# A fused alignment and three-layer cross-attention kernel: a new order of products, evictions and leaks within a period

### Which function is being tuned?

```python
# align
scores = hidden @ target.T; attn = softmax(scores); ti = attn @ target
x = tanh(concat(hidden, ti) @ trans_W + trans_b) + hidden
# layer i of 3; q = x, k = v = context in layer 0, q = k = v = enc later
Q, K, V = relu(q @ Wq + bq), relu(k @ Wk + bk), relu(v @ Wv + bv)
scores = where(sum(k, -1) == 0, NEG, Q K^T / sqrt(64))      # per head
attn = softmax(scores) * (sum(q, -1) != 0)
enc = layer_norm(attn @ V + q) * gamma + beta
enc = leaky_relu(enc @ Wff + bff, 0.2) + enc
```

### What was edited?

The step order of a period is rewritten: in periods whose attention is in a later layer both value products come ahead of the second scores; the keys follow the queries; both feed halves stand together, and `back` and `blend` are no longer cut in two and come behind them where no alignment is being closed. The keys' eviction comes ahead of the turns, the second exponentials behind the eviction of the natural layout. The queries are evicted by ScalarE late in the period in place of VectorE early in it. The natural layout is turned into bank 7. GpSimd waits for both leaked halves before it adds.

```diff
         BANK_MIX = 2
-        BANK_NATURAL, BANK_K = 4, 4
+        BANK_K = 4
         BANK_Q, BANK_AL_SCORES = 5, 5
         BANK_V, BANK_ROW = 6, 6
-        BANK_ZT, BANK_AL_TURN = 7, 7
+        BANK_NATURAL, BANK_ZT, BANK_AL_TURN = 7, 7, 7
         BANK_FF = (7, 6)
...
@@ -337,67 +337,60 @@
                         step("center", feed)
                     else:
                         step("values_0", attend)
+                        step("values_1", attend)
                         step("maxes_0", attend)
                         step("spread", feed)
                         step("scores_1", attend)
                         step("exps_0", attend)
-                        step("values_1", attend)
                         step("maxes_1", attend)
                         step("center", feed)
-                        step("exps_1", attend)
                     step("natural", project)
                     step("align_taken", opened_at(k - 1))
                     step("queries", project)
+                    step("keys", project)
 
                 def late():
                     step("natural_out", project)
                     if not few_keys:
+                        step("exps_1", attend)
                         step("values_out", attend)
-                        if closing is None:
-                            step("align_split", opening)
-                    step("queries_out", project)
+                        step("keep", project)
+                    step("keys_out", project)
                     if closing is not None:
                         step("centered", feed)
                     step("align_low", closing)
-                    step("turn_0", attend)
-                    step("turn_1", attend)
-                    step("turn_2", attend)
-                    step("turn_3", attend)
-                    step("keep", project)
-                    step("weights", attend)
-                    step("align_rest", closing)
+                    for j in range(HEADS):
+                        step(f"turn_{j}", attend)
                     step("norm", feed)
                     step("norm_out", feed)
+                    if few_keys:
+                        step("keep", project)
+                    step("align_rest", closing)
                     step("norm_parts", feed)
-                    step("keys", project)
+                    step("weights", attend)
                     step("row", project)
-                    step("keys_out", project)
                     step("row_out", project)
-                    if few_keys or closing is not None:
-                        step("align_split", opening)
+                    step("align_split", opening)
+                    if closing is None:
+                        step("queries_out", project)
                     step("mix", attend)
                     step("mix_out", attend)
                     if closing is not None:
                         step("normed", feed)
-                    step("align_turn", closing)
-                    step("align_turn_out", closing)
-                    step("align_out_0", closing)
-                    step("back_0", attend)
-                    step("blend_0", attend)
-                    if closing is not None:
-                        step("back_1", attend)
-                        step("blend_1", attend)
-                    step("align_out_1", closing)
-                    if k < 3:
-                        step("align_add", closing)
-                    if closing is None:
+                        step("align_turn", closing)
+                        step("align_turn_out", closing)
+                        step("queries_out", project)
+                        step("align_out_0", closing)
+                        step("back", attend)
+                        step("blend", attend)
+                        step("align_out_1", closing)
+                        if k < 3:
+                            step("align_add", closing)
+                        step("align_turned", closing)
+                    else:
                         step("align_parts", opening)
                         step("encode_first", coming)
-                    step("align_turned", closing)
                     step("feed_0", feed)
-                    if closing is None:
-                        step("back_1", attend)
-                        step("blend_1", attend)
                     if feed is not None:
                         step("row_taken", project)
                     step("feed_1", feed)
@@ -405,7 +398,15 @@
                     if closing is not None:
                         step("align_parts", opening)
                         step("encode_first", coming)
-                    step("leak", feed)
+                    through = feed is not None and feed.l == LAYERS - 1
+                    if not through:
+                        step("leak", feed)
+                    if closing is None:
+                        step("back", attend)
+                        step("blend", attend)
+                    if through:
+
+                        step("leak", feed)
                     step("encode", feed)
                     step("align_scores", opening)
                     step("align_probs", opening)
...
             def natural(u):
 
-                pe.wait_ge(kraw_rd, u.n * DT)
+                if not isinstance(u.n, int) or u.n > 2:
+                    pe.wait_ge(u_rd, (u.n - 2) * DT)
...
             def keys(u):
 
-                pe.wait_ge(nat_rd, u.n + 1)
+                pe.wait_ge(kraw_rd, u.n * DT)
                 for m in range(DT):
...
-            def back(u, m):
-                pe.wait_ge(att_rd, u.n * DT + (m + 1))
-                for s in range(ST):
-                    mm = pe.transpose(ps[:, BANK_MIX + m, s * P:(s + 1) * P], att_t[:, m, s * P:(s + 1) * P], ident[:])
-                mm.then_inc(back_mm, 1)
-
-            def back_0(u):
-                back(u, 0)
-
-            def back_1(u):
-                back(u, 1)
+            def back(u):
+                for m in range(DT):
+                    pe.wait_ge(att_rd, u.n * DT + (m + 1))
+                    for s in range(ST):
+                        mm = pe.transpose(ps[:, BANK_MIX + m, s * P:(s + 1) * P], att_t[:, m, s * P:(s + 1) * P], ident[:])
+                    mm.then_inc(back_mm, 1)
 
             def row_taken(u):
...
             def norm(u):
 
-                pe.wait_ge(u_rd, u.n * DT)
+                pe.wait_ge(nat_rd, u.n + 3 if not isinstance(u.n, int) else min(u.n + 3, batches * LAYERS))
+
+                if isinstance(u.n, int) and u.n + 3 > batches * LAYERS:
+                    pe.wait_ge(u_rd, u.n * DT)
                 for s in range(ST):
                     pe.wait_ge(z_rd, u.n * ST + (s + 1))
                     for m in range(DT):
...
+            def queries_out(u):
+                act.wait_ge(q_mm, u.n + 1)
+                for m in range(DT):
+                    ins = act.activation(qt[u.c][:, m, :], bank2(BANK_Q)[:, m, :], ACT.Relu, bias=col(COL_BQ, u.l, m))
+                ins.then_inc(q_rd, 1)
...
                     pool.wait_ge(out_sent, u.stored * 16)
-                for m in range(DT):
-                    pool.wait_ge(ffl_rd, u.n * DT + (m + 1))
+
+                pool.wait_ge(ffl_rd, u.n * DT + DT)
+                for m in range(DT):
                     pool.tensor_tensor((final if last else enc_t[u.c])[:, m, :], ff[:, m, :], ln_t[:, m, :], ALU.add).then_inc(enc_rd, 1)
                 if last:
...
-            def queries_out(u):
-                dve.wait_ge(q_mm, u.n + 1)
-                for m in range(DT):
-                    ins = dve.tensor_scalar(qt[u.c][:, m, :], bank2(BANK_Q)[:, m, :], cols[:, COL_BQ, u.l, m:m + 1], 0.0, ALU.add, ALU.max)
-                ins.then_inc(q_rd, 1)
...
-            def blend(u, m):
+            def blend(u):
                 dve.wait_ge(rscale_rd, u.n + 1)
-                dve.wait_ge(back_mm, u.n * DT + (m + 1))
-                for s in range(ST):
-                    for j in (m, m + 2):
-                        h = HEAD_OF_SLOT[j]
-                        at = s * P + DH * (h % 2)
-                        ins = dve.scalar_tensor_tensor(res[:, s, h * DH:(h + 1) * DH], ps[:, BANK_MIX + m, at:at + DH], rscale[:, s, j:j + 1],
-                                                       enc_n[u.c][:, s, h * DH:(h + 1) * DH], ALU.mult, ALU.add)
-                    if m == DT - 1:
-                        ins.then_inc(res_rd, 1)
-
-            def blend_0(u):
-                blend(u, 0)
-
-            def blend_1(u):
-                blend(u, 1)
+                for m in range(DT):
+                    dve.wait_ge(back_mm, u.n * DT + (m + 1))
+                    for s in range(ST):
+                        for j in (m, m + 2):
+                            h = HEAD_OF_SLOT[j]
+                            at = s * P + DH * (h % 2)
```

(16 more changed lines are left out.)

### What does the profiler show before the change?

The page is one execution under the profiler, slowest core; times in us unless marked ns, Lnnn a source line. Parts: engine busy times, 40 slices in busy tenths (PEclk is TensorE's granted clock), DMA queues, the critical chain, the costliest instruction groups (busy, mean ns, idle before and its releaser), DMA issues.

```text
span 2669.0 us, 72142 instructions
## 1 busy us (share of the span) xinstructions
PE 2628.8 (98%) x21760; PEld 2286.0 (86%) x21760; DVE 2270.7 (85%) x8415; ACT 2047.6 (77%) x7617; POOL 1098.5 (41%) x1540
## 2 busy tenths in 40 slices
PE   7999999999999999999999999999999999999998
PEld 6888888888888888888888888888888888888886
DVE  6888888888888888888888888888888888888887
ACT  4777777777777777777777777777777777777776
POOL 3343434343443434343434444343434344444332
PEclk9999999999999999999999999999999999999999
DMA  3010100000000101000000001010000000000000
GB/s 99 8 32 2 33 6 28 16 18 17 18 27 8 33 1 33 6 28 10 25 17 18 27 8 33 2 33 6 29 6 28 16 18 27 8 20 14 14 2 17
DMA packets 62526, 52.72 MB, mean 20 GB/s; under 512 B 20450, under 2 KB 62114, under 8 KB 62116
## 3 DMA queue, kind: packets, MB, share of 16 engines
q1 hardware_dynamic: 62116, 47.69, 6.0%
HBM read 30.89 MB, written 16.78 MB: 18 GB/s over the span
## 4 chain that ended last, share of the span: by engine, by line
PE 90%; ACT 4%; DVE 3%; issue 1%; POOL 1%; DMA 1%; SPq 0%; POOLq 0%; DVEq 0%; ACTq 0%
PE ps L532 15%; PE ps L534 13%; PE ps L533 12%; PE ps L677 12%; PE ps L711 11%; PE ps L696 10%; PE ps L718 4%; PE ps L737 3%; PE ps L612 3%; PE ps L600 2%; PE ps L632 2%; PE ps L556 2%; ACT prob L847 1%; PE ps L661 1%; PE ps L566 1%
## 5 line engine op out<-in xcount | busy, mean ns | idle before, releaser
L847 ACT ACTIVATE prob<-ps,nmax 128x256 f32<-128x256 f32 (+1 forms) x1536 | 627.2, 431 | 49.3 <-DVE nmax L1043 49.2
L1043 DVE TENSOR_REDUCE nmax<-ps 128x2 f32<-128x512 f32 (+1 forms) x768 | 397.7, 559 | 25.5 <-PE ps L677 17.4
L847 ACT ACTIVATION_READ_ACCUMULATOR prob<-ps,nmax 128x1 f32 x1536 | 327.7, 213 | 0.0
L696 PE MATMUL ps<-ident,prob 128*128 128x128 f32 (+1 forms) x2560 | 318.6, 275 | 5.0 <-ACT prob L847 4.5
L696 PEld LDWEIGHTS ps<-ident,prob 128*128 128x128 f32 (+1 forms) x2560 | 283.8, 142 | 16.8 <-ACT prob L847 9.9
L875 ACT ACTIVATE ff<-ps,cols 128x256 f32<-128x256 f32 x384 | 182.1, 474 | 145.7 <-PE ps L534 138.6
L532 PE MATMUL ps<-ln_hi,w_hi 128*128 128x256 f32 x768 | 249.6, 325 | 2.4 <-DVE ln_lo L1116 2.4
L921 POOL TENSOR_TENSOR kt_a<-kt_raw,keep_row 128x256 f32<-128x256 f32 (+1 forms) x126 | 76.7, 631 | 336.8 <-ACT keep_row L832 336.8
L534 PE MATMUL ps<-ln_hi,w_lo 128*128 128x256 f32 x768 | 215.3, 280 | 0.0
L533 PE MATMUL ps<-ln_lo,w_hi 128*128 128x256 f32 x768 | 215.1, 280 | 0.0
L862 ACT ACTIVATE ln_t<-ps,cols 128x256 f32<-128x256 f32 x384 | 209.4, 639 | 4.8 <-PE ps L737 4.8
(11 more groups left out here) (315 smaller groups left out, 9190.7 us busy)
## 6 DMA issues: line engine op xcount, KB each, us to landing
out_t<-final SPq DMA_DIRECT2D x64, 256.0 KB, 2.2
xt_a<-in_x_t SPq DMA_DIRECT2D x21, 256.0 KB
xt_b<-in_x_t SPq DMA_DIRECT2D x21, 256.0 KB
xt_c<-in_x_t SPq DMA_DIRECT2D x21, 256.0 KB
prob_t<-in_w_qkvf SPq DMA_DIRECT2D x6, 512.0 KB, 4.0
ct_a<-in_ctx_t SPq DMA_DIRECT2D x21, 77.0 KB
cn_a<-in_ctx_n SPq DMA_DIRECT2D x21, 77.0 KB
ct_b<-in_ctx_t SPq DMA_DIRECT2D x21, 77.0 KB
```

Of the source, the lines that this page charges most:

```text
L696: mm = pe.transpose(bank2(j)[0:n, b, s * P:(s + 1) * P], prob[:, s, j, t:t + n], ident[:])
L847: act.activation(prob[:, s, j, 0:n], bank2(2 * s + j // 2)[:, j % 2, 0:n], ACT.Exp, bias=nmax[:, s, j:j + 1], accum_out=p_sum[:, s, j:j + ...
L1043: dve.tensor_reduce(nmax[:, s, 2 * pair:2 * pair + 2], bank2(2 * s + pair)[:, :, 0:n], AX.X, ALU.max, negate=True).then_inc(max_rd, 1)
```

### How fast was the old version?

| | |
|---|---|
| time, median of three | 2672.11 us |
| the profiled execution: its time, its span | 2671.12 us, 2669.0 us |
| TensorE busy (granted clock 0.996 of full speed) | 2628.8 us (98%) |
| VectorE, ScalarE, GpSimd busy | 2270.7 (85%), 2047.6 (77%), 1098.5 (41%) |
| chain that ended last: TensorE, ScalarE, VectorE | 90%, 4%, 3% |
| one period with later layers throughout, first score product (1563.72) to the next (1577.34) | 13.62 us |
| mean of a feed eviction, of a leak, of a maximum over one pair of heads | 474, 473, 559 ns |

### What did the forecast say?

TensorE was taken to bound the kernel, 2628.8 us busy in a span of 2669.0. From 2672 us, 37 were taken off for a shorter TensorE stream and 21 added for waits: about 2655 us, range 2632 to 2682.

### Faster or slower?

Change in run time: +4.8%.

The changed kernel took 2800.36 us (median of four, 2797.64 to 2801.55) against 2672.93 us for the kernel before beside it: 1.0476 times as long, 95% interval 1.0458 to 1.0494, or 127 us more. It was forecast 17 us faster.

A forecast was written before the change was run, and what follows sets the result against it.

The forecast's parts named there:

- Joined groups shorten TensorE's stream by 37 us: TensorE, whole kernel: some 363 joins at about 0.09 us, 32 us, plus possibly some second-score loss; 37 us counted.
- The ring takes about 13.7 us: Later-layer periods: first exponential through norm split, feed and blend to next exponential, about 13.7 us against TensorE's 13.3.
- The other four periods give a lead, which pays for 1.0 us of the ring's waits a round: Remaining four periods: ScalarE and VectorE run 0.8 to 1.5 us ahead, cutting later-layer waits to 1.0 us a round.
- ScalarE has time for the queries where they now stand: Queries' eviction: ScalarE takes it from VectorE, about 0.75 us a period, in a place where it has time.
- The blend behind the leak is on the ring: From split norm to next first exponential: the blend, now behind the leak, counts 1.64 us of the 4.8 together.

### Why the prediction went wrong

The forecast was 2655 us (2632 to 2682), 17 us faster; the kernel took 2800. The main cause is a ring through ScalarE and VectorE that became longer than TensorE's work: from one first exponential over the evictions of the natural layout, values and keys, the turns, the norm's eviction and split, the feed, the leak, the blend and the first maximum to the next first exponential it takes 14.40 us in a later-layer period, which had taken 13.62, while TensorE's own stream in it is 13.60.

The largest return came from undoing a collision that the early keys' eviction brings about. With GpSimd's multiplication of the keys held back until the norm was split, and nothing else changed, the kernel took 2739.0 us, 61 less. With the keys' eviction moved behind the norm's it took 2743.9 us, 56 less. The two are not to be added, since in the second GpSimd also starts only when the split is over. And the 56 are about the balance of two: the six periods of a round that close no alignment gained 81 us, some 20 more than by GpSimd's wait, and the three that close one lost 28, as TensorE then waited for the eviction of the turned alignment probabilities (28.7 us over the kernel, where the changed kernel waits 1.4).

**"Joined groups shorten TensorE's stream by 37 us" failed.** The forecast gave 0.09 us for each group joined to another, and hoped for part of the 0.09 ahead of the second scores. The values and the queries with keys did get shorter when joined, but their neighbours got longer, and TensorE's stream in a later-layer period is 13.60 us where it was 13.63, not 13.3: the first scores now follow transposes and start 0.53 us after them where four transposes otherwise take 0.36, the natural transposes take 0.41 in place of 0.35 behind scores, and the second scores keep their 0.09. With the values alone joined in the kernel before, where only the stream counts, the time was 2676.1 against 2674.6 us, ratio 1.0007 (0.9998 to 1.0016). With no gain here, 37 us of the forecast fall away.

**"The ring takes about 13.7 us" named the right mechanism and was mis-sized; this is the step that decided.** Its parts: from the first exponential to the split norm 8.17 + 0.72 = 8.89 us were expected and 9.55 measured; from there to the next first exponential 4.8 expected and 4.85 measured. Of the missing 0.66 us, 0.54 are the low half of the norm's split, 1.29 us where 0.75 were taken, because GpSimd now multiplies the keys at that moment (1661.50 to 1663.18, with the split from 1661.30 to 1662.59). The prediction moved the eviction and forgot what the eviction releases. That GpSimd does it is shown: held back, the split is at 0.75 us and the period at 13.86, 0.54 less. What the two contend for is not shown by a run. The Trainium skill, "SBUF — State Buffer", section "Who interferes with whom", says that a VectorE instruction with two inputs in SBUF contends with a GpSimd instruction that reads SBUF, as the second input goes through a read interface that they share. The trace agrees: the split of the low half and the first step of the weights have only SBUF inputs and stretch (1.29 for 0.75, 0.69 for 0.22 us).

**"The other four periods give a lead, which pays for 1.0 us of the ring's waits a round" failed.** None of the five later-layer periods is near TensorE's 13.6. The very first behind those that close an alignment takes 14.42 us already. ScalarE and VectorE can't run ahead in a ring that also passes through TensorE's turns, norm and feed. So these periods lose 4.07 us a round, 85 us in all, where 21 were expected.

**The opening period was overlooked.** In the period that opens an alignment and closes none the ring costs even more: it grew from 14.52 to 16.02 us, 1.5 us a round and some 31 us over 21 rounds. The change also moved VectorE's split of the next context from ahead of the turns to just ahead of the blend, into the ring. With it put back on top of GpSimd's wait the period fell from 15.71 to 15.25 us and the kernel from 2739.0 to 2731.5, so it is a part and not the whole.

Together: 17 us faster was the forecast; 37 us of gain that did not come, 64 of waits more in the later-layer periods and 31 in the opening ones make it about 115 slower, of the 127 measured. Most of the rest lies ahead of the first score product and behind the last period's, 8.6 us.

**What was right:** ScalarE has time for the queries where they now stand. Given back to VectorE, they made the kernel 20 us slower, all of it in the opening period, 17.15 us in the round read. The blend behind the leak is on the ring, as said, but put back as it was it cost 64 us more, as the leak, GpSimd's additions and the split of them then follow the blend.

**What stays open:** with GpSimd's wait and the early context split the kernel still takes 57 us more than before. In every variant of the changed kernel in which the norm's split is not stretched, most later-layer periods still take 13.84 to 13.9 us. With the keys evicted late, TensorE had 2.5 us of norm, row and mix to cover 2.70 us of eviction and split, where before it had the keys' products as well. With those put back too, its wait for the split norm fell from 28.9 to 3.0 us over the kernel, so they were what had covered it. But it then waited for the second exponentials, which now stand behind the natural eviction, and in the periods that close an alignment the norm waited for the natural eviction, whose bank it shares in the new order (22.7 us), and the kernel took 2758.7 us. An order with cover for both was not tried, nor was the natural eviction's old place, its old bank, or GpSimd's start on the first leaked half, each by itself.

### What carries over to other kernels?

Before work is moved to lengthen a bounding engine's runs, ask what the moved work was hiding: here 1.5 us of key products stood where they covered an eviction and a split. Then close the ring of dependences once around, over all engines, and compare it with the bounding engine's period; and for each eviction that comes earlier, look at what it releases, and whether that collides with an engine on the ring. Where an experiment wins back part of a loss, look at every kind of period: here 56 us won back were some 81 in six periods of a round, less 28 in the other three. A join is priced by both of its ends: the group behind it gets a new neighbour.

### What did the runs show of the hardware?

- A wait added to GpSimd made the kernel 61 us faster. Two VectorE instructions that take 0.75 us together took 1.29 beside two GpSimd instructions, which themselves took 1.68 in place of 1.44 us.
- What a group of matmuls loses at its start depends on what runs ahead of it, as far as these traces have it: products behind transposes or scores lose 0.09 us, scores behind products 0.09, natural transposes behind scores 0.06 against behind products (0.41 for 0.35), and scores behind four transposes 0.17 (0.53 for 0.36). Joining groups moves these losses around.
